# Splitting W into two halves: the high half cast straight from PSUM, the low half formed from both planes

**Profile.** The page is one execution under the profiler, slowest core; times in us unless marked ns, Lnnn a source line. Parts: engine busy times, 40 slices in busy tenths (PEclk is TensorE's granted clock), DMA queues, the critical chain, the costliest instruction groups (busy, mean ns, idle before and its releaser), DMA issues.

```text
span 512.9 us, 9807 instructions
## 1 busy us (share of the span) xinstructions
PE 427.2 (83%) x2624; PEld 254.3 (50%) x2625; DVE 316.9 (62%) x650; ACT 266.2 (52%) x419; POOL 167.8 (33%) x363
## 2 busy tenths in 40 slices
PE   1065778699899999621899999999999999999990
PEld 0044545245455555310665656656566575665640
DVE  3969997567988877753555473754737557375120
ACT  1569998244344443220654764748557495564310
POOL 5567000244756655524202314023140321402121
PEclk9999899999999999955699999999999999999996
DMA  5013432579898998413955959869598695905224
GB/s 182 7 35 70 143 78 65 147 248 316 265 289 230 270 262 226 148 52 94 294 198 148 307 172 280 264 180 310 138 297 257 192 293 136 308 17 69 41 42 66
DMA packets 38817, 91.48 MB, mean 178 GB/s; under 512 B 8796, under 2 KB 17774, under 8 KB 38766
## 3 DMA queue, kind: packets, MB, share of 16 engines
q1 hardware_dynamic: 25982, 62.51, 36.1%
q0 software_dynamic: 8224, 27.31, 25.4%
q10 hardware_dynamic: 4576, 1.24, 1.1%
HBM read 65.31 MB, written 21.73 MB: 170 GB/s over the span
## 4 chain that ended last, share of the span: by engine, by line
PE 50%; DMA 1%; ACT 0%; POOLq 0%; DVE 0%; issue 0%; ACTq 0%
PE psW L1435 22%; PE psA L1454 16%; PE psW L1454 8%; PE psT L1420 3%; DMA arena<-rows,gidx 1%; PE psA L1420 0%; POOLq L113 0%; DVE xln L1178 0%; ACT xln L709 0%; PE psW L1420 0%; ACT xTs L702 0%; ACTq L709 0%; POOLq L526 0%
## 5 line engine op out<-in xcount | busy, mean ns | idle before, releaser
L1435 PE MATMUL psW<-xTs,arena 128*128 128x336 f16 x768 | 112.1, 308 | 1.0 <-ACT xTs L702 1.0
L1435 PEld LDWEIGHTS psW<-xTs,arena 128*128 (+1 forms) x768 | 75.7, 99 | 37.0 <-issue 1.2
L1204 DVE SCALAR_TENSOR_TENSOR arena<-staging,arena 128x1024 f32 x56 | 66.1, 1222 | 45.0 <-ACT arena L721 44.7
L1454 PE MATMUL psA<-arena,xin 128*128 (+3 forms) x384 | 85.5, 379 | 0.0
L527 POOL DMA_INDIRECT out<-xb,dest_i x16 | 25.1, 1571 | 179.3 <-ACT xb L709 179.3
L1454 PEld LDWEIGHTS psA<-arena,xin 128*128 128x128 f16 (+1 forms) x384 | 40.9, 107 | 38.6
L1296 PE MATMUL psW<-arena,xTs 128*128 128x512 f16 x240 | 54.5, 379 | 2.7 <-issue 2.7
L1296 PE MATMUL psA<-arena,xTs 128*128 128x512 f16 x240 | 55.2, 379 | 1.4 <-DMA arena<-staging 1.4
L721 ACT ACTIVATE arena<-staging 128x1024 f32 x56 | 56.0, 1046 | 0.1
L574 ACT ACTIVATE arena<-arena,whi 128x128 f16<-128x128 f16 x144 | 43.8, 391 | 16.1 <-DVE arena L852 16.1
L1272 PE MATMUL psW<-arena,xTs 128*128 x256 | 37.7, 294 | 16.7 <-issue 15.8
(11 more groups left out here) (181 smaller groups left out, 595.2 us busy)
## 6 DMA issues: line engine op xcount, KB each, us to landing
staging<-w1u SPq DMA_DIRECT2D x32, 512.0 KB, 5.1
staging<-w2u SPq DMA_DIRECT2D x32, 512.0 KB, 5.8
xb<-bias SPq DMA_DIRECT2D x10, 512.0 KB, 8.2
xb<-x POOLq DMA_DIRECT2D x10, 512.0 KB, 8.1
out<-arena SPq DMA_DIRECT2D x10, 512.0 KB, 7.6
rows<-staging SPq DMA_DIRECT2D x10, 512.0 KB, 4.4
xin<-x SPq DMA_DIRECT2D x8, 512.0 KB, 5.6
arena<-b SPq DMA_DIRECT2D x8, 512.0 KB
```

Of the source, the lines that this page charges most:

```text
L1204: dve.scalar_tensor_tensor(base[:, 1, :], staging[:, u, :], SCALE, base[:, 0, :], ALU.mult, ALU.subtract).then_inc(S["lo_done"], 1)
L1435: ins = pe.matmul(psH[:, f], slot[:, wpart, k // 2, cols], xsT[:, part, k, :], start=(k == 0 and part == 0 and wpart == 0), stop=(k == KB ...
L1454: ins = pe.matmul(psY[p][0:n, b, :], hT[:, part, f, first:first + n], slot[:, wpart, RING + f, b * HALF:(b + 1) * HALF], start=(f == 0 and ...
```

**Old kernel.**

| what | before |
|---|---|
| time, median of 3 runs | 515.25 us (514.47 to 516.48) |
| the profiled execution's own time | 514.71 us |
| its span | 512.9 us |
| PE busy | 427.2 us (83%) |
| DVE busy | 316.9 us (62%) |
| ACT busy | 266.2 us (52%) |
| 44 to 91 us: DVE, ACT, PE busy | 42.37, 41.85, 36.28 of 47.00 us |
| 106 to 186 us: DVE, ACT, PE busy | 63.33, 35.97, 78.66 of 80.00 us |

**Computes.**

```python
def _L0_gnn_ref(x, nnz_weight, bias, edge_index):
    row, col = (edge_index[0], edge_index[1])
    W = jnp.zeros((OUTDIM, INDIM), dtype=nnz_weight.dtype).at[row, col].add(nnz_weight)
    return x @ W.T + bias
...
edge_index = jnp.stack([src, dst])
x = x + _L0_gnn_ref(_layernorm(x, axis=-1), edge_weight, L0_gnn_bias, edge_index)
x = x + _L0_ffn_ref(_layernorm(x, axis=-1)[None], L0_ffn_router_w, ...)[0]
```

**Change tried.** ScalarE casts plane 0 of a bank straight from PSUM to float16 as the high half. VectorE then subtracts that half from plane 0 (the rest, in the place of `tsum`) and adds plane 1 to the rest, which gives the low half. The copy of plane 1 and the sum of the planes are gone. The high half is now the rounded plane 0 instead of the rounded sum. TensorE, where it waited for the sum (to reuse a place in PSUM), now waits for the low half.

```diff
--- before.py
+++ after.py
@@ -244,7 +244,7 @@
         s = {}
         for name in """k32_in consts_in edges_in biases_in ffn_bias_in pads_set codes_set quant_done edges_turned
                        wtab_done range_turned range_done range_row hot_done hotl_done hoth_done
-                       code1h_done code1h_used bank_done codeW_done plow_done tsum_done whigh_done wlow_done dve_passed pool_passed act_passed sp_passed
+                       code1h_done code1h_used bank_done codeW_done wrest_done whigh_done wlow_done dve_passed pool_passed act_passed sp_passed
                        xln_done hi1_done lo1_done t1_done aggr_done
                        gnn_done x1_done stats_done xln2_done hi2_done lo2_done t2_done
                        router_done
@@ -574,21 +574,13 @@
                     ins = act.activation(hot4[:, k, :], hot4[:, k, :], ACT.Copy, scale=w4[:, k:k + 1])
                 ins.then_inc(S["hoth_done"], 1)
 
-            def take_low_plane(b):
+            def take_high(b):
 
                 act.wait_ge(S["bank_done"], b + 1)
-                if b >= 2:
-                    act.wait_ge(S["wlow_done"], b - 1)
-                act.copy(tsum[:, b % 2].rearrange("p (w n) -> p w n", n=P),
-                         psB[b % 2].rearrange("p h (w a n) -> p (h w) a n", a=2, n=P)[:, :, 1, :]
-                         ).then_inc(S["plow_done"], 1)
-
-            def take_high(b):
-
-                act.wait_ge(S["tsum_done"], b + 1)
                 if b % 2 == 0 and b >= 4:
                     act.wait_ge(w_in[b // 2 % 2], SHI * 16 * (b // 4))
-                act.copy(stage[:, b % 4, :, 0, :], tsum[:, b % 2].rearrange("p (w n) -> p w n", n=P)
+                act.copy(stage[:, b % 4, :, 0, :],
+                         psB[b % 2].rearrange("p h (w a n) -> p (h w) a n", a=2, n=P)[:, :, 0, :]
                          ).then_inc(S["whigh_done"], 1)
 
             for g in range(SCALED):
@@ -606,18 +598,12 @@
                     for g in range(scaled, groups_for(min(b + 1, BANKS - 1))):
                         scale_group(g)
                         scaled = g + 1
-                    take_low_plane(b)
-                    if b >= 1:
-                        take_high(b - 1)
+                    take_high(b)
                 high1(1, 1)
-                take_high(BANKS - 1)
             with act.If(other):
                 with act.Fori(SCALED + 1, GROUPS) as g:
                     scale_group(within(g, SCALED + 1, GROUPS - 1))
-                take_low_plane(0)
                 for b in range(BANKS):
-                    if b < BANKS - 1:
-                        take_low_plane(b + 1)
                     take_high(b)
                 high1(1, 1)
             act.wait_ge(S["wlow_done"], BANKS)
@@ -941,18 +927,16 @@
                                             pairs(codes[:, P * w:P * w + P]), mine, ALU.is_equal)
                 ins.then_inc(S["code1h_done"], 1)
 
-            def take_sum(b):
-
-                dve.wait_ge(S["plow_done"], b + 1)
-                to = tsum[:, b % 2].rearrange("p (w n) -> p w n", n=P)
-                dve.tensor_tensor(to, psB[b % 2].rearrange("p h (w a n) -> p (h w) a n", a=2, n=P)[:, :, 0, :], to,
-                                  ALU.add).then_inc(S["tsum_done"], 1)
-
             def take_low(b):
 
+                planes = psB[b % 2].rearrange("p h (w a n) -> p (h w) a n", a=2, n=P)
+                rest = tsum[:, b % 2].rearrange("p (w n) -> p w n", n=P)
                 dve.wait_ge(S["whigh_done"], b + 1)
-                dve.tensor_tensor(stage[:, b % 4, :, 1, :], tsum[:, b % 2].rearrange("p (w n) -> p w n", n=P),
-                                  stage[:, b % 4, :, 0, :], ALU.subtract).then_inc(S["wlow_done"], 1)
+                dve.tensor_tensor(rest, planes[:, :, 0, :], stage[:, b % 4, :, 0, :], ALU.subtract
+                                  ).then_inc(S["wrest_done"], 1)
+                dve.wait_ge(S["wrest_done"], b + 1)
+                dve.tensor_tensor(stage[:, b % 4, :, 1, :], planes[:, :, 1, :], rest, ALU.add
+                                  ).then_inc(S["wlow_done"], 1)
 
             def low1(t, h):
                 dve.wait_ge(S["hi1_done"], t + 1)
@@ -965,10 +949,8 @@
             with dve.If(plain):
                 done = FILLS
                 for b in range(BANKS):
-                    if b >= 3:
-                        take_low(b - 3)
                     if b >= 2:
-                        take_sum(b - 2)
+                        take_low(b - 2)
                     code_bank(b)
                     if b == 1:
                         low1(0, 0)
@@ -976,10 +958,7 @@
                         hot_group(g + 1)
                         low_group(g)
                         done = g + 1
-                take_low(BANKS - 3)
-                take_sum(BANKS - 2)
                 take_low(BANKS - 2)
-                take_sum(BANKS - 1)
                 low1(1, 1)
                 take_low(BANKS - 1)
             with dve.If(other):
@@ -994,9 +973,7 @@
                         code_group(b, 2 * i + 1, 1 - b % 2)
                     code_group(b, GROUPS - 1, b % 2)
                     if b >= 1:
-                        take_sum(b - 1)
                         take_low(b - 1)
-                take_sum(BANKS - 1)
                 take_low(BANKS - 1)
                 low1(1, 1)
 
@@ -1278,7 +1255,7 @@
                 pe.wait_ge(S["code1h_done"], b + 1)
                 pe.wait_ge(S["hoth_done"], within(((firsts[BANKW - 1] + GRP - 1) >> 2) + 1, 1, GROUPS))
                 if b >= 2:
-                    pe.wait_ge(S["tsum_done"], b - 1)
+                    pe.wait_ge(S["wlow_done"], b - 1)
                 step(b, b % 2, firsts, True).then_inc(S["bank_done"], 1)
 
             def group(b, g, r, start):
@@ -1367,7 +1344,7 @@
                 if t == 0:
 
                     pe.wait_ge(S["lo1_done"], 2)
-                    pe.wait_ge(S["tsum_done"], BANKS)
+                    pe.wait_ge(S["wlow_done"], BANKS)
                     products(1, 1, (0, 1, 2, 3))
                     products(0, 0, (KB - 1,))
                     return
```

**Outcome.** New time over old: 1.003, so close to no change.

| | time, median | runs | ratio to before, 95% |
|---|---|---|---|
| before | 514.68 us (512.13 to 517.69) | 20 | |
| changed | 516.66 us (514.53 to 517.24) | 20 | 1.003 (1.0017 to 1.0042) |

By the ratio the change costs 0.003 x 515 = 1.5 us: clear of noise, small. The bare medians of the table lie 2.0 us apart; what follows goes by the ratio, as a second set of runs of both kernels has medians 1.2 us apart and a ratio of 1.0033. In the profiled executions the span went from 512.9 to 513.9 us, ScalarE's busy time from 266.2 to 258.3 us, VectorE's from 316.9 to 318.3 us, TensorE's from 427.2 to 428.0 us.

The account below looks back on a forecast made before the run. The prediction took VectorE to bound the kernel in the stage that builds W. From 515.25 us it added 1.4 for lost overlap and took off 0.95 for vanished waits: about 515.7 us, range 513.8 to 517.4.

Parts of the forecast that it names:

- lost overlap: VectorE's two passes per bank in the W stage become dependent: 0.11 us more per bank, about 1.4 us over 13 banks.
- 0.95 us given back: W stage, ahead of the fifteenth bank: VectorE's waits for a cast queued behind the next bank's copy vanish, roughly 0.95 us.
- ScalarE's saved pass wins nothing at once: W stage: ScalarE loses one pass of 0.59 us per bank, but is not the bound there.
- The tail that comes to about the same: From the last bank's sums to the last low half: about 4.2 us before, about the same afterwards.
- TensorE's new wait costs nothing: W stage: TensorE's new wait for the low half ends before the codes that it awaits anyway.
- The shift is carried whole: Stages behind the W stage start from its end and carry its whole shift.
- The prediction's strongest rival: W stage: relieved ScalarE scales one-hot groups earlier, waits vanish, about 3 us back, 512.3 us; faster by over 0.5% given 0.07.

**Why the prediction was right, and which term was off.**

It said 515.7 us, no difference beyond 0.5%, with a slip of 1.4 us from lost overlap and 0.95 us given back. Measured were 516.66 us and a ratio of 1.003 (1.0017 to 1.0042), a loss of about 1.5 us. So the direction, the range and the main mechanism held, and the size was off: 0.45 us net were forecast, a third of what came. One step of the sum failed, the 0.95 us.

**Main cause of the loss.** VectorE bounds the stage that builds W, up to the codes of the 15th of 16 banks, and its two passes per bank, formerly of different banks, now depend on each other. They start 0.72 us apart instead of 0.60, so the period of a bank is 3.80 us instead of 3.68. Shown from both sides: with only such a wait added to the kernel before, the pair stood 0.78 us apart, the period was 3.87 us, and the time rose by 2.5 us (ratio 1.0048, 1.0031 to 1.0065). With the dependent passes of the changed kernel moved apart in the banks alone, by one independent pass, the time fell to 515.26 us, that of the kernel before (0.9999, 0.9982 to 1.0017). With those of the last bank moved apart as well, by the low half of a row tile, it fell to 512.60 us (0.9954, 0.9939 to 0.997), below the kernel before.

**That ScalarE's saved pass wins nothing at once: right.** Its busy time fell by 7.9 us and the kernel got no faster; VectorE bounds the stage. The waits of VectorE on it from 44 to 91 us were only 2.7 us before and 1.6 after.

**The size of the lost overlap, 0.11 us a bank: right**, 0.12 measured. The second pass starts 0.04 us after the first one's end. The Trainium skill's "Perfetto Trace Analysis", section "DVE / Act Engine Instruction", has the semaphore update visible to all engines only after the end that the profiler reports; the trace agrees with a gap of that kind. The skill's "VectorE: DVE Perf Modes", section "The DRAIN you can't avoid", reports 8 copies that take as long with a semaphore after each as with one at the end, and says that "the semaphore costs nothing extra here". That agrees with the trace for the increment, as passes that each raise a semaphore start 0.60 us apart, before the one ahead ends; a wait on the engine's own last pass costs 0.12 us here, and 0.18 us where the pass waits on a second semaphore as well.

**0.95 us of waits that fall away ahead of the 15th bank's codes: this is the step that failed.** The waits did go: 0.84 us ahead of the 4th bank's codes, and 0.51 us near 54 us, of which a part came from a slow stretch of TensorE (granted clock 0.61) in that one execution. (Of the 2.7 us of waits from 44 to 91 us only this last part, 0.43 us by the profile, lies ahead of the 15th bank's codes.) What was left out is what stands against them. The old order let the low half lag by a bank, so ahead of any bank's codes VectorE had one pass less behind it; the new order puts that pass, 0.73 us, ahead. It takes back most of the 0.84 us. A further 0.39 us, by which VectorE's first pass on a bank starts later, is a matter of the one profiled execution of the kernel before, not of the change: that kernel with one wait added at the end of the stage has it too. The sum by the traces is 12 x 0.12 + 0.73 + 0.39 - 1.35 = 1.2 us, and 1.09 were measured; against the kernel with the added wait, with waits of 0.84 and 0.33 us and without the 0.39, it is 1.0, and 0.85 were measured. The prediction had 0.45.

**The tail that comes to about the same: nearly right, with one term not seen.** From the 15th bank's codes to the last low half it took 11.46 us instead of 11.75. But then VectorE idles behind the branch that ends the stage, 2.18 us before, 2.74 and 2.29 in two executions of the changed kernel. With the last bank's first pass moved ahead of a row tile's low half, so that the last pass no longer starts behind an open wait, the idle time was 1.27 us, and 1.18 with the banks' passes apart too. That points to the last wait still open, and not the last pass, as what this time counts from. With a wait alone added ahead of the last low half of the kernel before it was 2.58 us instead of 2.18, the right way, but two executions of the changed kernel differ by as much.

**TensorE's new wait costs nothing: right.** The low half that it waits for ends at 67.02 us, the codes that it waits for anyway at 68.14, and in the kernels that keep this wait and move the passes apart the loss is gone. **The shift is carried whole: right**, 1.55 and 1.17 us still at 230 us, in spite of a stretch at a granted clock of 0.72 that a stall of the kernel before makes up for.

**The prediction's strongest rival, 512.3 us because a relieved ScalarE ends the waits,** did not come in the changed kernel. The kernel with the passes apart came to about that time, 512.60 us, but not in that way alone: its gain over the kernel before lies mostly at the end of the stage, where it takes 2.67 us instead of 3.48 from ScalarE's first pass on the last bank to the last low half (89.77 to 92.44, 90.15 to 93.63), and idles 1.18 us instead of 2.18 behind the branch. The shorter chain from PSUM to the low half and VectorE's order both enter there. What the order alone would do in the kernel before was not run.

Open is how much of the loss is the tail's: 0.1 to 0.6 us, as the idle time behind the branch differs between two executions. Also open is why moving the tail's first pass alone won 3 us where its trace shows 1.3 to 1.8, or some 0.4 more with its slow stretch of TensorE taken out.

**What to carry to other kernels.**

On an engine that bounds a stage, count starts, not busy time: the same passes in a dependent order take longer. When a rewrite turns a pair of independent passes into a chain, put another pass between them, or keep the old skew by one step. (Keeping the skew was not run here.) And count the passes that stand ahead of each item when the skew changes, not only those per item. A single trace can hold a slow stretch of TensorE that shows as waits elsewhere: look at the granted clock stretch by stretch before a wait is put down to a change.

**What the runs showed of the hardware.**

VectorE's passes of 0.68 us start 0.60 us apart if independent, 0.72 if the second waits for the first, 0.78 if it also waits on a second semaphore.

Behind the branch the first instruction of VectorE came 3.0 to 3.5 us after the release of the last open wait (the end of the pass that released it), while the time since the start of the last pass was between 1.9 and 3.4 us:

| kernel | last release | first behind the branch | from release | from start of last pass |
|---|---|---|---|---|
| before | 93.23 | 96.49 | 3.26 | 2.86 |
| before, one wait at the end | 93.79 | 97.10 | 3.31 | 3.28 |
| before, one wait per bank | 96.13 | 99.40 | 3.27 | 2.87 |
| changed | 94.21 | 97.69 | 3.48 | 3.44 |
| changed, again | 94.24 | 97.25 | 3.01 | 2.98 |
| changed, banks apart | 94.32 | 97.35 | 3.03 | 3.00 |
| changed, tail apart | 92.79 | 95.91 | 3.12 | 1.95 |
| changed, both apart | 91.27 | 94.31 | 3.04 | 1.87 |

By the section "DVE / Act Engine Instruction" of "Perfetto Trace Analysis" the Trainium skill has the sequencer free for the next instruction once this one is in the wait queue. If the waits here were all held there, an open wait would not hold the branch back; the two kernels with the tail apart, 1.95 and 1.87 us from the last pass against 2.86 to 3.44 in the others, suggest that it does. Whether these waits, which the kernel writes as calls of their own, are held in that queue is not shown. Nor is a second candidate excluded: the traces have transfers of the instruction queues in this stretch (in the kernel before between 93.5 and 94.5 us and again from 97), so the loading of code behind the branch may have a part in the idle time and in its change from one execution to the next.

TensorE, after 4.20 us without work, had a granted clock of 0.72 over the next stretch of 6 us (0.50 from 108 to 110 us), and from the first turn of a row tile to the second it took 1.69 us longer than in the kernel before, which had 1.00 after 0.92 us without work. In the second execution of the changed kernel it was 0.50 from 108 to 110 us too, after 3.77 us without work.

Stretches at the lower clock also came and went between executions of code that is the same up to there: from 50 to 54 us the granted clock was 0.61 in the kernel before and 1.00 in the kernel with one wait added at the end, and the 15th bank's codes, for the same order, started at 83.22 us after a stretch at 0.57 and at 82.79 without one.
